# One ring of six PSUM banks for scores, maxima and all later stages of a decoder layer, and a schedule of its own for the last batch

## Chip, cores and metric

One core of one Trainium2 chip runs the whole kernel in one launch. The metric is device time in microseconds (us). The engines are TensorE (PE in the profile, its weight loads PEld), VectorE (DVE), ScalarE (ACT), GpSimd (POOL) and SyncE (SP), which issues the DMAs. Each engine works through its own list of instructions in the order in which it is written, and waits for others by semaphores. TensorE writes only to PSUM, which has eight banks of 128 partitions by 512 fp32 columns.

## What is computed

Four batches of 512 positions of width 128 go through one decoder layer. Sixteen heads have a width of 8.

```python
x = x + attn(layernorm(x))          # causal, with a power-law decay added to the scores
x = x + xattn(layernorm(x), ctx)    # 77 context positions, masked by batch
x = x + ffn(layernorm(x))           # shared expert + the best 2 of 8 experts
# attn: scores = Q K^T / sqrt(8) + decay; softmax; times V; times Wo
# ffn:  routed = sum over the 2 chosen of w_e * (silu(x Wg_e) * (x Wu_e)) Wd_e
```

## The kernel before

Attention and cross-attention first compute each row's maximum and then the exponentials of the transposed scores with that maximum taken off inside the matmul. To keep fp32 accuracy with bf16 operands, queries and keys are split into three bf16 parts each, written to DRAM and read back as stacks of 125 rows (`Qs`, `Ks`, `Qx`, `Kx_all`). The maxima go the same way: VectorE reduces each tile of scores to negated maxima (`s_max`, `c_max`), GpSimd splits them into parts, TensorE turns them, ScalarE copies them to `mxT` or `mxxT`, and SyncE sends them by DMA into the last three rows of `Qs` or `Qx`.

The work of a batch is laid out in **slots of four steps**. `run_slots` walks through 12 slots for each batch `s`: these hold the scores of self-attention (`s_scores`, `s_exp`, the decay by `s_decay` on GpSimd or, for two tiles in ten, on VectorE, and `s_values`). Beside them runs a unit `u`, the batch before: its cross-attention in its slots 0 to 11 and its experts in slots 12 to 17, these beside the batch after the next. Tables for each engine (`PE_AT`, `ACT_AT`, `DVE_AT`, `POOL_AT`, `SP_AT`, `MAX_AT`, `X_MAX`, `X_SCORES`) say at which slot and step an engine's list gets which piece. So a table sets only the order within each list; what starts when is then settled by the waits.

The last batch (`TAIL`, number 3) has no batch behind it. It is cut into two halves of 256 positions, the units `(3, 0)` and `(3, 1)`, "first half" and "second half" below. They take every second place of the same tables, the second half `LAG = 2` slots behind the first. The experts of batch 2 run beside their beginning.

**PSUM.** A `Ring` hands out banks in turn: `use` makes TensorE wait until the bank's last user has been read ("freed"). There are three rings of two banks: `sc` for scores of self-attention, `m` for its maxima, projections and transposes, and `cb` for all of cross-attention and experts. The second half of the last batch works in `m`. Two single banks hold the sums of `s_values` (`sa`) and of `c_values` and the experts' outputs (`xa`).

Of the kernel before, what the change touches and what calls it, by code (L numbers as in the profile page):

```python
# [13 lines left out]
P = 128  # L14
B = 4
# [36 lines left out]
LAG = 2  # L52
# [8 lines left out]
X_SCORES = [(8, 1), (8, 1), (8, 2), (8, 2), (8, 3), (8, 3), (9, 0), (9, 0), (9, 1), (9, 2), (9, 2), (10, 0), (10,  # L61
# [11 lines left out]
DVE_AT = dict(tail=(8, 0), stats=(2, 2), project=(5, 3), mask=(2, 0), context=(4, 3), heads=(1, 1), result=(2, 1),  # L73
# [6 lines left out]
             rows={0: (11, 0), 1: (1, 3), 2: (4, 3), 3: (7, 3)}, store=(16, 1))  # L80
# [67 lines left out]
def x_max_at(u):  # L148
    return X_MAX[0::2] if in_two(u) else X_MAX


def x_scores_at(u):
    return X_SCORES[0::2] if in_two(u) else X_SCORES

# [5 lines left out]
def run_slots(slot):  # L160
    for s in range(B):
        for i in range(SLOTS):
            slot(i, s=s, us=[(i + SLOTS * n, (s - 1 - n, 0)) for n in range(min(s, 2))])
    for i in range(2 * SLOTS):
        slot(i, us=[(i, (TAIL, 0)), (i - LAG, (TAIL, 1)), (i + SLOTS, (TAIL - 1, 0))])

# [24 lines left out]
def decoder_layer(nc, x, ctx_in, mask, w, bias_cols, bias_rows, wgu, wd, gate, squares, decay, sel, iota,  # L191
# [5 lines left out]
    with ctx:  # L197
# [161 lines left out]
        m_ready, m_free = sem("m_ready"), [sem("m_free0"), sem("m_free1")]  # L359
        sc_ready, sc_free = sem("sc_ready"), [sem("sc_free0"), sem("sc_free1")]  # L360
# [15 lines left out]
        c_ready, c_free = sem("c_ready"), [sem("c_free0"), sem("c_free1")]  # L376
# [14 lines left out]
        def _(pe):  # L391
# [55 lines left out]
            def s_scores(b, t):  # L447
# [7 lines left out]
                last.then_inc(sc_ready, 1)  # L455
# [19 lines left out]
            def s_tail(b):  # L475
                pe.wait_ge(sa_free[0], sa.emptied((b, 0)))
                ps = use(cb, ("tail", b))
                turn(ps, lambda t: Nh[:, 0, P * t:P * t + P]).then_inc(c_ready, 1)
# [26 lines left out]
            def output_bias():  # L505
# [3 lines left out]
                mm(ps[:, 0:P], bv_b[:, :], w_sb[:, WO, :]).then_inc(c_ready, 1)  # L509

            def context():
# [4 lines left out]
                last.then_inc(c_ready, 1)  # L516

            def context_keys():
                pe.wait_ge(cb.freed("ctx"), cb.emptied("ctx"))
                ps = use(cb, "kx")  # L520
                mm(ps[:, 0:B * NK], w_sb[:, WXK, :], cT[:, :]).then_inc(c_ready, 1)

            def context_values():
# [3 lines left out]
                last.then_inc(c_ready, 1)  # L527
# [139 lines left out]
            def slot(i, s=None, us=()):  # L667
                for j in range(STEPS):
# [29 lines left out]
                    for iu, u in us:  # L698
                        at_ = (iu, j)
                        for n, place in enumerate(x_max_at(u)):  # L700
                            if at_ == place:
                                c_max(u, n)
                        for v, place in enumerate(PE_AT["c_values"]):
                            if at_ == place:
                                c_values(u, v)
                        for t, place in enumerate(x_scores_at(u)):
                            if at_ == place:
                                c_score(u, t)
                        if at_ == PE_AT["last"] and not u[1]:
                            s_values(u[0], SLOTS - 1)  # L710
                        if at_ == PE_AT["heads"]:
                            s_heads(u)
                        if at_ == PE_AT["at"]:
                            s_at(u)
                        if at_ == PE_AT["out"]:
                            s_out_proj(u)
                        if at_ == PE_AT["c_norm"]:
                            c_norm(u)
                        if at_ == PE_AT["c_queries"]:
                            c_queries(u)  # L720
                        if at_ == PE_AT["c_turn"]:
                            c_max_turn(u)
                        for half in x_halves(u):
                            if at_ == PE_AT["c_tail"][half]:
                                c_tail(u, half)
                        if at_ == PE_AT["e_in"]:
                            experts_in(u)
                        if at_ == PE_AT["logits"]:
                            logits(u)
                        if at_ == PE_AT["e_turn"]:  # L730
                            weights(u)
                        for c in range(FC - 1):
                            if at_ == PE_AT["wt"][c]:
                                expert_weight(u, c)
                        for c in range(FC):
                            if at_ == PE_AT["expert"][c]:
                                expert(u, c)
                        for c in range(FC):
                            if at_ == PE_AT["y"][c]:
# [929 lines left out]
```

## Time and profile before

| | |
|---|---|
| time, median of 3 runs | 495.88 us (493.72 to 497.27) |
| profiled execution, whole time | 497.95 us |
| profiled execution, span of its instructions | 496.2 us |
| busy: TensorE, VectorE, GpSimd, ScalarE | 68%, 54%, 47%, 40% of the span |
| mean granted TensorE clock | 0.876 |

The busy shares say that no engine is full. The whole time is 1.75 us longer than the span, which runs from the first instruction to the last. The granted clock is given as a share of 2.4 GHz; 0.5 is the lower of its two levels, 1.2 GHz.

### The profile page before, as it was taken

How to read it: one execution, taken by the hardware profiler on the slowest of the kernel's cores; microseconds unless marked ns; L12 is line 12 of the kernel's file. 1: busy time of each engine (PE TensorE's matmuls, PEld its weight loads, DVE VectorE, ACT ScalarE, POOL GpSimd, SP SyncE). 2: the span in 40 equal slices, each digit the busy share in tenths (PEclk: the TensorE clock that was granted, in tenths of full speed). 3: DMA queues.
4: the chain of work that ended last, by engine and by line, in shares of the span. 5: the costliest groups of instructions: out<-in, count | busy, mean ns of one | idle time of the engine just before them, and what ended most of it. 6: DMA issues, size and time to landing. Idle time of an engine off the chain costs nothing.

```text
span 496.2 us, 6852 instructions
## 1 busy us (share of the span) xinstructions
PE 339.7 (68%) x2307; PEld 172.1 (35%) x2338; DVE 268.0 (54%) x650; ACT 198.6 (40%) x387; POOL 233.5 (47%) x316
## 2 busy tenths in 40 slices
PE   2257678377766788676787977777767567456685
PEld 1113243123324323343353333334522334332363
DVE  4255648256637754577567637675741356521464
ACT  2103455145551576344344754452368222125210
POOL 7544776677762755464156556632666311001100
PEclk9756989799978999789898997999999759859589
DMA  1595106405052403100524013005000001320000
GB/s 50 132 148 135 65 22 133 88 1 96 23 122 86 86 2 70 26 25 1 128 87 99 2 47 51 3 0 127 23 7 0 3 0 38 76 37 4 0 3 19
DMA packets 19845, 25.62 MB, mean 52 GB/s; under 512 B 2327, under 2 KB 18107, under 8 KB 18515
## 3 DMA queue, kind: packets, MB, share of 16 engines
q1 hardware_dynamic: 19019, 24.50, 22.4%
q10 hardware_dynamic: 792, 0.69, 0.5%
q8 instruction: 19, 0.31, 0.3%
q14 instruction: 15, 0.12, 0.1%
HBM read 18.65 MB, written 6.01 MB: 50 GB/s over the span
## 4 chain that ended last, share of the span: by engine, by line
PE 36%; DVE 21%; DMA 8%; issue 8%; ACT 7%; POOL 5%; SPq 1%; ACTq 0%; POOLq 0%; DVEq 0%
PE bank L393 32%; DVE mx L1330 6%; DMA Qx<-qx_scr 4%; DVE mxx L1444 4%; ACT Px L1172 2%; DMA Ks<-k_scr 2%; PE bank L482 2%; DMA qx_scr<-qx_part 1%; POOL Ps L958 1%; DVE Ps L1338 1%; POOL rstdx L934 1%; ACT xe L1139 1%; DVE ga L1525 1%; ACT th L1197 1%; PE bank L402 1%
## 5 line engine op out<-in xcount | busy, mean ns | idle before, releaser
L958 POOL TENSOR_TENSOR Ps<-Ps,dec 128x512 f32<-128x512 f32 x128 | 161.3, 1278 | 92.0 <-ACT Ps L1107 91.9
L1330 DVE TENSOR_REDUCE mx<-bank 128x1 f32<-128x384 f32 (+3 forms) x176 | 107.4, 636 | 81.5 <-PE bank L393 80.8
L1107 ACT ACTIVATE Ps<-bank 128x512 f32<-128x512 f32 x128 | 74.6, 594 | 93.8 <-PE bank L393 74.6
L393 PE MATMUL bank<-Ks,Qs 125*128 125x128 bf16 (+3 forms) x256 | 68.0, 328 | 8.0 <-DMA Ks<-k_scr 7.5
L393 PE MATMUL bank<-Qs,Ks 128*128 128x384 bf16 (+3 forms) x240 | 55.2, 307 | 20.2 <-DVE Ps L1338 18.3
L393 PE MATMUL bank<-diag_b,id_b 128*128 128x128 bf16 (+2 forms) x168 | 43.2, 257 | 33.7 <-DVE mx L1330 13.7
L393 PE MATMUL bank<-xeT,wgu_sb 128*128 128x512 f32 (+1 forms) x100 | 47.4, 593 | 9.7 <-DVE hm L1537 3.6
L393 PE MATMUL bank<-Ps,Vs 128*32 128x256 f32 (+3 forms) x512 | 48.0, 471 | 0.0
L393 PEld LDWEIGHTS bank<-diag_b,id_b 128*128 128x128 bf16 x176 | 17.6, 100 | 77.8 <-DVE mx L1330 36.8
L1172 ACT ACTIVATE Px<-bank 77x512 f32<-77x512 f32 x64 | 35.4, 589 | 22.0 <-PE bank L393 19.9
L1338 DVE TENSOR_TENSOR Ps<-bank,dec 128x512 f32<-128x512 f32 x32 | 22.0, 686 | 34.1 <-ACT bank L1111 33.3
L1444 DVE TENSOR_REDUCE mxx<-bank 128x5 f32<-128x385 f32 (+1 forms) x48 | 26.0, 577 | 22.6 <-PE bank L393 22.3
L393 PEld LDWEIGHTS bank<-Qs,Ks 128*128 128x128 bf16 x256 | 22.6, 102 | 44.5 <-DVE Ps L1338 25.4
L1197 ACT ACTIVATE th<-bank 128x512 f32<-128x512 f32 (+1 forms) x25 | 12.8, 510 | 41.7 <-PE bank L393 41.7
L393 PE MATMUL bank<-Kx_all,Qx 125*128 125x77 bf16 x256 | 17.6, 213 | 16.1 <-DMA Qx<-qx_scr 10.8
L393 PEld LDWEIGHTS bank<-Ks,Qs 125*128 125x128 bf16 x256 | 25.6, 105 | 7.8 <-issue 1.9
L393 PEld LDWEIGHTS bank<-xeT,wgu_sb 128*128 128x128 f32 x100 | 19.4, 219 | 21.0 <-DVE hm L1537 10.4
L393 PE MATMUL bank<-Qx,Kx_all 128*128 128x512 bf16 (+1 forms) x76 | 21.9, 356 | 5.4 <-ACT Px L1172 3.7
L1111 ACT ACTIVATE bank<-bank 128x512 f32<-128x512 f32 x32 | 18.8, 587 | 12.3 <-PE bank L393 11.3
L393 PEld LDWEIGHTS bank<-wd_sb,hm 128*128 128x128 f32 x160 | 21.5, 201 | 5.6 <-issue 3.2
L393 PE MATMUL bank<-wd_sb,hm 128*128 128x128 f32 x160 | 22.3, 285 | 1.1 <-DVE hm L1522 1.1
L393 PEld LDWEIGHTS bank<-Kx_all,Qx 125*128 125x128 bf16 x256 | 13.1, 106 | 24.1 <-issue 13.8
(153 smaller groups left out, 438.4 us busy)
## 6 DMA issues: line engine op xcount, KB each, us to landing
Qs<-q_scr SPq DMA_DIRECT2D x21, 192.0 KB
Qx<-qx_scr SPq DMA_DIRECT2D x9, 384.0 KB
Ks<-k_scr SPq DMA_DIRECT2D x14, 128.0 KB
Ks<-k_scr SPq DMA_DIRECT2D x7, 192.0 KB
q_scr<-q_part SPq DMA_DIRECT2D x3, 384.0 KB, 2.5
k_scr<-k_part SPq DMA_DIRECT2D x3, 384.0 KB, 2.5
qx_scr<-qx_part SPq DMA_DIRECT2D x3, 384.0 KB, 2.5
Qx<-qx_scr SPq DMA_DIRECT2D x6, 192.0 KB
```

The source lines that it names most:

```text
L393: return pe.matmul(dst, lhsT, rhs, start=start, stop=stop, skip_group_check=True)
L402: last = pe.transpose(ps[:, P * t:P * t + P], src(t), id_f[:, :])
L482: last = pe.transpose(ps[:, P * t:P * t + P], src(t), id_f[:, :])
L934: pool.tensor_tensor(r, r, half_, ALU.pow).then_inc(steps, 1)
L958: pool.tensor_tensor(Ps[:, t % TPG, :], Ps[:, t % TPG, :], dec[:, kind_of(t), :], ALU.mult).then_inc(dec_pool, 1)
L1107: act.activation(Ps[:, t % TPG, :], sc.bank((b, t))[:, :], ACT.Exp, scale=SCALE)\
L1111: act.activation(sc.bank((b, t))[:, :], sc.bank((b, t))[:, :], ACT.Exp, scale=SCALE)\
L1172: act.activation(Px[0:NK, t % 8, :], r.bank(key)[0:NK, :], ACT.Exp, scale=SCALE)\
L1197: act.activation(th[:, c % 2, cols], src, ACT.Tanh, scale=0.5).then_inc(tanh_done[u[1]], 1)
L1330: dve.tensor_reduce(mx[:, qt, g:g + k], m.bank(key)[:, 0:k * w_].rearrange("p (h k) -> p h k", k=w_), axis=AX_X, op=ALU.max, negate=True). ...
L1338: dve.tensor_tensor(Ps[:, t % TPG, :], sc.bank((b, t))[:, :], dec[:, kind_of(t), :], ALU.mult).then_inc(sc.freed((b, t)), 1)
L1444: dve.tensor_reduce(mxx[:, qt, h:h + k], r.bank(key)[:, 0:k * NK].rearrange("p (h k) -> p h k", k=NK), axis=AX_X, op=ALU.max, negate=True) ...
```

## The change

The three rings become one, of banks 0 to 5. `m`, `sc` and `cb` are three names for it, with one semaphore `m_ready` for "written" and one "freed" semaphore for each bank. Every use therefore gets the next of six banks in TensorE's order, whatever stage it belongs to, and waits for the use six places before it. The sums move to banks 6 and 7.

The last batch gets tables of its own (`PE_TAIL` and the like, `TAIL_MAX`, `TAIL_SCORES`). `LAG` is now counted in steps: 4 steps, one slot, where it was two slots. So each piece of the second half stands one slot behind the same piece of the first. In TensorE's list, the second half's queries (`c_queries`) now stand ahead of the first half's maxima (`c_max`), and ScalarE's list has the copy `c_out` of both halves ahead of the scaling `e_norm`. In both halves the experts' first matmuls stand ahead of the routing weights' transposes (`e_turn`).

Three places shift for the other batches: some cross-attention scores by one step, the mask's preparation on VectorE by one step, and SyncE's store of a finished batch from (16, 1) to (17, 1), which is behind the wait for a row of maxima at (4, 3) of the next batch but one (16 - 12 = 4).

```diff
-LAG = 2
+LAG = 4
+LAG_BEFORE = 0
...
-X_SCORES = [(8, 1), (8, 1), (8, 2), (8, 2), (8, 3), (8, 3), (9, 0), (9, 0), (9, 1), (9, 2), (9, 2), (10, 0), (10,
+X_SCORES = [(8, 1), (8, 1), (8, 2), (8, 3), (8, 3), (9, 0), (9, 0), (9, 1), (9, 1), (9, 2), (9, 2), (10, 0), (10,
...
-DVE_AT = dict(tail=(8, 0), stats=(2, 2), project=(5, 3), mask=(2, 0), context=(4, 3), heads=(1, 1), result=(2, 1),
+DVE_AT = dict(tail=(8, 0), stats=(2, 2), project=(5, 3), mask=(2, 1), context=(4, 3), heads=(1, 1), result=(2, 1),
...
-             rows={0: (11, 0), 1: (1, 3), 2: (4, 3), 3: (7, 3)}, store=(16, 1))
+             rows={0: (11, 0), 1: (1, 3), 2: (4, 3), 3: (7, 3)}, store=(17, 1))
+
+
+TAIL_MAX = [(5, 2), (5, 3), (6, 0), (6, 1), (6, 1), (6, 2)]
+TAIL_SCORES = [(8, 0), (8, 2), (8, 2), (8, 3), (9, 0), (9, 1), (10, 0), (10, 2)]
+PE_TAIL = dict(last=(0, 1), heads=(0, 3), at=(1, 2), out=(2, 0), c_norm=(3, 1), c_queries=(3, 3), c_turn=(7, 0),
+               c_values=[(9, 0), (9, 2), (10, 0), (11, 0)], c_tail=[(11, 1), (11, 2)], e_in=(12, 3), logits=(13, 3),
+               e_turn=(15, 0), wt=[(16, 3), (17, 1), (17, 2), (18, 0)],
+               expert=[(13, 3), (14, 2), (15, 0), (15, 2), (16, 0)], y=[(17, 3), (18, 0), (18, 2), (18, 2), (19, 0)])
+ACT_TAIL = dict(last=(0, 2), at=(1, 2), c_norm=(3, 0), c_front=(3, 1), c_queries=(3, 3), c_turn=(7, 0),
+                c_out=[(9, 3), (11, 0)], e_norm=(12, 2), e_in=(13, 0), logits=(13, 2), e_turn=(15, 0),
+                expert=[(14, 0), (14, 3), (15, 1), (15, 3), (16, 1)])
+DVE_TAIL = dict(heads=(1, 1), result=(2, 1), c_project=(4, 0), c_tail=[(11, 3), (12, 0)], routing=(13, 1),
+                combine=(13, 3), expert=[(14, 0), (14, 3), (15, 1), (15, 3), (16, 1)],
+                wt=[(17, 0), (17, 1), (17, 2), (18, 0)], y=(19, 0))
+POOL_TAIL = dict(c_norm=(2, 1), c_split=(6, 3), e_norm=(12, 2), e_split=(13, 2))
+SP_TAIL = dict(queries=(3, 1), c_rows=(6, 3), store=(18, 2))
...
-    for i in range(2 * SLOTS):
-        slot(i, us=[(i, (TAIL, 0)), (i - LAG, (TAIL, 1)), (i + SLOTS, (TAIL - 1, 0))])
+    for i in range(3 * SLOTS):
+        slot(i, us=[(0, 0, (TAIL, 0)), (LAG, 0, (TAIL, 1)),
+                    (LAG_BEFORE - STEPS * SLOTS, STEPS * SLOTS, (TAIL - 1, 0))])
+
+
+def places(i, j, us):
+    for start, first, u in us:
+        step = STEPS * i + j - start
+        if step >= first:
+            yield divmod(step, STEPS), u
...
-        m_ready, m_free = sem("m_ready"), [sem("m_free0"), sem("m_free1")]
-        sc_ready, sc_free = sem("sc_ready"), [sem("sc_free0"), sem("sc_free1")]
+        m_ready, m_free = sem("m_ready"), [sem(f"m_free{i}") for i in range(6)]
...
-        sc = Ring(bank[0:2], sc_ready, sc_free)
-        m = Ring(bank[2:4], m_ready, m_free)
-        sa = Ring(bank[4:5], None, sa_free)
-        cb = Ring(bank[5:7], c_ready, c_free)
+
+        m = sc = cb = Ring(bank[0:6], m_ready, m_free)
+        sa = Ring(bank[6:7], None, sa_free)
         xa = Ring(bank[7:8], None, xa_free)
...
-                    for iu, u in us:
-                        at_ = (iu, j)
+                    for now, u in places(i, j, us):
+                        table = PE_TAIL if in_two(u) else PE_AT
```

The last edit is the same for every engine, and all waits on `sc_ready` and `c_ready` become waits on `m_ready`.

## Rows read from the trace of the kernel before

**Rows 1.** Stretches: engines' busy us (x instructions), granted clock (PEclk), DMA share, GB/s.

```profile
280.00:300.00 20.00, 16.64 (x130) 6.46 (x131) 9.59 (x19) 12.60 (x25) 12.10 (x14) 1.00 0.23 47
...
460.00:480.00 20.00, 14.53 (x54) 10.24 (x54) 11.27 (x57) 4.67 (x13) 3.04 (x12) 0.61 0.00 1
```

**Rows 2.** Who TensorE waited for, whole run: us in total, times, longest.

```profile
PE bank L393 <- DVE Ps L1338: 18.3, 18, 1.8
PE bank L393 <- DVE mx L1330: 13.7, 25, 2.8
...
PE bank L482 <- ACT xe L1139: 10.3, 4, 5.1
```

**Rows 3.** Timeline of TensorE, one batch: start, us, instruction, [idle before <- releaser].

```profile
273.03 0.39 PE L393 MATMUL bank<-Qs,Ks 128*128 128x256 bf16 x2 [0.74 <-DVE Ps L1338]
...
290.42 0.39 PE L393 MATMUL bank<-Qx,Kx_all 128*128 128x512 bf16 x1 [0.74 <-ACT Px L1172]
...
292.92 0.28 PE L393 MATMUL bank<-diag_b,id_b 128*128 128x256 bf16 x1 [0.85 <-ACT mxT L1060]
...
326.25 0.63 PE L482 MATMUL bank<-id_f,xn 128*128 128x128 f32 x4 [1.34 <-DVE ga L1525]
...
330.27 1.10 PE L393 MATMUL bank<-xnT,w_sb 128*128 128x512 f32 x2 [0.49 <-DVE ga L1525]
...
344.36 1.12 PE L393 MATMUL bank<-xeT,wgu_sb 128*128 128x512 f32 x2 [0.67 <-DVE hm L1537]
```

**Rows 4.** Timelines of TensorE and VectorE, the same batch, other waits.

```profile
265.03 0.23 PE L393 MATMUL bank<-diag_b,id_b 128*128 128x128 bf16 x1
...
267.02 0.39 PE L393 MATMUL bank<-Qs,Ks 128*128 128x384 bf16 x2 [1.08 <-DVE Ps L1338]
...
297.55 0.22 PE L393 MATMUL bank<-diag_b,id_b 128*128 128x128 bf16 x1
...
298.39 0.49 DVE L1346 TENSOR_TENSOR atx<-bank,denx 128x128 f32<-128x128 f32 x2
...
313.36 0.39 PE L393 MATMUL bank<-Qs,Ks 128*128 128x256 bf16 x2 [1.57 <-DVE Ps L1338]
...
317.69 0.40 PE L643 MATMUL bank<-id_b,comb_part 128*128 128x128 bf16 x4 [1.49 <-POOL comb_part L968]
```

**Rows 5.** Timelines of SyncE and TensorE around a stored batch.

```profile
350.07 0.73 SPq L818 DMA_DIRECT2D Qs<-mxT  x1
...
352.52 0.38 PE L393 MATMUL bank<-diag_b,id_b 128*128 128x512 bf16 x1 [1.47 <-DMA Qs<-mxT]
```

**Rows 6.** Timelines of TensorE and SyncE, queries of the last batch.

```profile
420.18 2.07 PE L393 MATMUL bank<-xeT,wgu_sb 128*128 128x512 f32 x4
...
427.03 0.67 PE L393 MATMUL bank<-xnT,w_sb 128*128 128x256 f32 x2
...
429.80 0.36 SPq L843 DMA_DIRECT2D qx_scr<-qx_part  x1
...
439.04 0.88 PE L393 MATMUL bank<-Kx_all,Qx 125*128 125x77 bf16 x11 [6.61 <-DMA Qx<-qx_scr]
```

**Rows 7.** Timeline of TensorE, the last batch's second half to the end.

```profile
448.80 0.83 PE L393 MATMUL bank<-Qx,Kx_all 128*128 128x256 bf16 x6 [1.21 <-DMA Qx<-mxxT]
...
457.91 0.44 PE L482 MATMUL bank<-id_f,xe 128*128 128x128 f32 x2 [2.79 <-ACT xe L1139]
...
461.21 1.12 PE L402 MATMUL bank<-id_f,Nh 128*128 128x128 f32 x4 [0.76 <-ACT Nh L1060]
...
464.41 2.02 PE L393 MATMUL bank<-xeT,wgu_sb 128*128 128x256 f32 x4
...
467.90 0.69 PE L482 MATMUL bank<-id_f,xe 128*128 128x128 f32 x2 [1.48 <-ACT xe L1139]
...
484.57 1.13 PE L393 MATMUL bank<-xeT,wgu_sb 128*128 128x256 f32 x4 [1.34 <-DVE hm L1522]
```

**Rows 8.** Groups of the page: busy us, mean ns of one; idle before.

```profile
L1172 ACT ACTIVATE Px<-bank 77x512 f32<-77x512 f32 x64 | 35.4, 589 | 22.0 <-PE bank L393 19.9
```

More of the change, by code:

```diff
@@ L705, in slot @@
                                 c_values(u, v)
                         for t, place in enumerate(x_scores_at(u)):
-                            if at_ == place:
+                            if now == place:
                                 c_score(u, t)
-                        if at_ == PE_AT["last"] and not u[1]:
+                        if now == table["last"] and not u[1]:
                             s_values(u[0], SLOTS - 1)
-                        if at_ == PE_AT["heads"]:
+                        if now == table["heads"]:
@@ L874, in slot @@
                             stacks_in(s, 1)
-                    for iu, u in us:
-                        if (iu, j) == SP_AT["queries"]:
+                    for now, u in places(i, j, us):
+                        table = SP_TAIL if in_two(u) else SP_AT
+                        if now == table["queries"]:
                             x_queries(u)
@@ L885, in slot @@
                             x_keys()
-                    for iu, u in us:
-                        if (iu, j) == SP_AT["c_rows"]:
+                    for now, u in places(i, j, us):
+                        table = SP_TAIL if in_two(u) else SP_AT
+                        if now == table["c_rows"]:
                             c_max_rows(u)
-                    for iu, u in us:
-                        if (iu, j) == SP_AT["store"]:
+                    for now, u in places(i, j, us):
+                        table = SP_TAIL if in_two(u) else SP_AT
+                        if now == table["store"]:
                             store_y(u)
@@ L1229, in slot @@
                                 context_keys()
-                    for iu, u in us:
-                        at_ = (iu, j)
+                    for now, u in places(i, j, us):
+                        table = ACT_TAIL if in_two(u) else ACT_AT
                         for t, place in enumerate(x_scores_at(u)):
-                            if at_ == place:
+                            if now == place:
                                 c_exp(u, t)
-                        if at_ == ACT_AT["last"] and not u[1]:
+                        if now == table["last"] and not u[1]:
@@ L1244, in slot @@
                             c_queries(u)
[L1245 removed]
+                        if now == table["c_turn"]:
                             c_max_row(u)
                         for half in x_halves(u):
[L1248 removed]
+                            if now == table["c_out"][1 if in_two(u) else half]:
                                 c_out(u, half)
[L1250 removed]
+                        if now == table["e_norm"]:
@@ L1576, in slot @@
                                 context_values()
-                    for iu, u in us:
-                        at_ = (iu, j)
+                    for now, u in places(i, j, us):
+                        table = DVE_TAIL if in_two(u) else DVE_AT
                         for n, place in enumerate(x_max_at(u)):
-                            if at_ == place:
+                            if now == place:
                                 c_max(u, n)
-                        if at_ == DVE_AT["heads"]:
+                        if now == table["heads"]:
                             s_heads(u)
-                        if at_ == DVE_AT["result"]:
+                        if now == table["result"]:
                             s_result(u)
                             c_stats(u)
-                        if at_ == DVE_AT["c_project"]:
+                        if now == table["c_project"]:
                             c_front(u)
                         for half in x_halves(u):
-                            if at_ == DVE_AT["c_tail"][half]:
+                            if now == table["c_tail"][half]:
                                 c_tail(u, half)
```

112 lines of the change are left out of this document (55 added, 57 removed).

## Prediction

> **What bounds the kernel now.** I read the stretches first. Even in the middle of a batch, with the clock granted in full (1.00, 2.4 GHz), TensorE works 16.64 of 20 us and no other engine more than 12.6 [rows 1]. So nothing is full, and the time lies in waits. The list of TensorE's waits comes next: 18.3 us in 18 waits on VectorE's decayed score tiles and 13.7 us in 25 waits on its maxima are waits for a bank, while the 10.3 us for the scaled `xe` are a wait for data [rows 2]. The timeline then says which of these a larger ring can take away. It falls into two parts with different limits: the batches, up to about 388 us, and the last batch's own end, where a stretch shows TensorE at 14.53 us of 20 though the granted clock is down at 0.61, between its two levels [rows 1].
>
> **The batches: a ring of six instead of pairs.** Rows 3 are six waits of one batch, 258 to 356 us, in which the bank two places back in its own pair was still unread while TensorE had nothing else allowed. Together 0.74 + 0.74 + 0.85 + 1.34 + 0.49 + 0.67 = 4.8 us [rows 3]. In each of them the use six places back, counted in TensorE's order over all rings, had been read by then, so I credit all six.
>
> Not every bank wait can be credited. The longest wait on a maximum, 2.8 us [rows 2], came while VectorE was doing the tail of cross-attention, the residual and its statistics; more banks don't make VectorE earlier. At 313.36 TensorE waited 1.57 us for a decayed tile, but the next thing that holds up the batch is the routing weights' transpose at 317.69, which waits for a chain through VectorE and GpSimd (1.49 us), and that chain does not start earlier. The 1.08 us at 267.02 lie where VectorE reduces tile after tile [rows 4]. I leave these at nothing; the upper bound below holds them.
>
> The ring also costs something that the pairs did not. Banks now come round in TensorE's order, so a tile that is read late blocks what comes six uses on. The tile whose decay ended just before 267.02 would hold up the maximum that started at 265.03, 2.0 us; the tail transpose of cross-attention that VectorE read until 298.39 + 0.49 = 298.88 would hold up the maximum that started at 297.55, 1.3 us, and the second tail transpose another in the same way [rows 4]. VectorE is busy then, so only its restart counts: one matmul (0.39 us at 267.02) and a handover, which I estimate at 0.6 us in each of the three places [rows 4]. Net, 4.8 - 1.8 = 3.0 us a batch. The time up to 388 us holds four batches, some 97 us each, and the first has no batch before it running beside it; I count three and a third: **10 us**. The bounds: nothing, if the blocking takes all that the larger ring gives, and 32 us, if both large groups of bank waits vanish whole (18.3 + 13.7) [rows 2]. I stay near the lower end because the row nearest to most of these waits is the one at 313.36, whose gain a chain behind it swallows [rows 4].
>
> **The store on SyncE.** SyncE sends a row of maxima at 350.07, right after a store of a finished batch for which it had waited, and TensorE waits 1.47 us for that row [rows 5]. The store now stands behind the row in SyncE's list. Nobody waits for a store except a later write of `x2`, slots on. I take **1.5 us**, once; the bounds are 0 (the row is ready only just before) and 3 (a second batch has the same order, so far without a wait). The mask's five small VectorE instructions and the shifted scores have slots of other work before anyone needs them: nothing, and a fraction of a microsecond if that cover were gone.
>
> **The last batch: queries.** The second half's `c_queries` ran at 427.03, behind the first half's first maxima, and these had waited for the first half's `Qx`. From there the path is fixed: 2.77 us to the write at 429.80, and 9.24 us from the write through DRAM to the maxima at 439.04, for which TensorE sat idle 6.61 us [rows 6]. The two DMA trips thus ran one after the other. Now the second half's `c_queries` (step 3 x 4 + 3, and 4 later: 19) stands ahead of the first half's maxima (step 22), in the same step as the last group of batch 2's gate and up matmuls and ahead of it; that group ran at 420.18 [rows 6]. So 427.03 - 420.18 = 6.85, **7 us**, and everything behind the second half's `Qx` moves with it. Below, 4: both halves' loads lie in SyncE's queue and may slow each other, and the pieces moved ahead lengthen TensorE's work before them. Above, 9: both halves' queries stand behind experts whose bank waits (1.34 at 326.25 in the batch before) get shorter [rows 3].
>
> **The last batch: from `Qx` to the end.** The second half's tail transpose came at 461.21, 12.4 us after its first scores at 448.80, though eight exponentials of 589 ns are 4.7 us [rows 7, 8]: the copy ahead of it stood on ScalarE behind the scaling for which TensorE waited 2.79 us at 457.91 [rows 7]. With the copy ahead of the scaling I take 4.7 + 1.8 for sums, copy and handovers, 6.5 instead of 12.4, so 5.9 us for this path. Then TensorE becomes the limit. From the second half's `xeT` at 467.90 to the last instruction (496.2) are 28.3 us; in the new order nearly all expert work of both halves lies behind that point, since it moves more than the first half's. The gate and up matmuls are ten groups of 1.13 us at full clock (484.57) and 2.02 at half (464.41), 11 to 20 us [rows 7]; down projections, weights and logits I put at as much as the 11 again. That is 22 us or more in place of 28.3 less the wait at its start, 1.48, so the room there is some 5 us and not all usable. Of both I count **4.5**, with bounds 0 (TensorE's work, at half clock, fills what the path gives) and 8. Bank waits such as 1.34 us at 484.57, where the second half's pair was full, are in it [rows 7].
>
> **Sum.** 10 + 1.5 + 7 + 4.5 = 23. The profiled execution took 497.95 us (span 496.2, and 1.75 around it), so 475 us; it lies 2.07 above the median of 495.88, and I predict **473 us** for the median.
>
> **The rivals.**
> - *Only the end gets faster.* The batches are bound by VectorE and by the chain through GpSimd, so the ring term is nil: 495.88 - 13 = 483, and up to 491 if the last terms come small. For it: rows 4. Against: in rows 3 nothing but the bank was missing. 16%, with 484 to 491 as its place.
> - *TensorE leads everything.* The bank waits vanish whole, 32 us instead of 10: 473 - 22 = 451 (445 to 462). For it: 16.64 of 20 us busy at full clock [rows 1]. Against: the waits for `xe` and for the routing stay [rows 2, 4]. 14%.
> - *Slower: the oldest of six blocks all.* On a single ring a score tile that waits for ScalarE or VectorE stops maxima and projections that had banks of their own. The price, if the waits credited above only move and VectorE has to idle for the new ones: 2.0 + 1.3 + 1.3 = 4.6 us a batch [rows 4], and about as much again at the expert tiles, which are read late too: 9.2 a batch, 30 in all, less the 13 that stay: 495.88 + 17 = 513. It decides from 13 / 3.3 = 4 us a batch. Against it: VectorE, which frees those banks, is working then. 7%.
> - *Slower by the clock.* The granted clock is 1.00 between 280 and 300 us, waits of 0.74 and 0.85 us included, and 0.61 where waits of 1.48 to 2.79 us follow each other [rows 1, 3, 7]. If shorter but more frequent waits on one ring brought such a stretch into each batch, 16.64 us of work would take up to 16.64 x (1 / 0.61 - 1) = 10.6 us more [rows 1], 35 in all: 473 + 35 = 508. 2%. The Trainium skill ("TensorE: Matmul & The Clock Gate", section "A second HAM failure mode: psum-queue depth-cycling") describes such a case: cycling through PSUM banks leaves TensorE idle between groups so often that its clock swings between the levels. By that rule the time would be this rival's; the trace does not bear it out, as the clock held through the waits on pairs of banks [rows 1, 3].
> - *It does not do what it says.* The second half's DMA still ends behind the first half's and no earlier than now, or the ring loses in the batches what the end gives: 491 to 500. 5%.
>
> **How the numbers follow.** My forecast, 462 to 484, gets 56%. The range goes from the ring term near its upper bound (28 instead of 10) to the ring term at nothing with small end terms (10 + 3 + 4 less): 455 to 490. It leaves out the two slower cases, the last one and the lowest part of the second. A measurement of this kernel tells about 1% (5 us) from no change: faster by more 0.86, within it 0.05, slower 0.09.
>
> **What would show it.** In the profile after, the waits on decayed tiles and maxima fall from 32 us to about half; a long wait stays behind the tail transposes; SyncE sends the row of maxima before the store; the second half's write of queries comes before the first half's maxima, and the 6.61 us wait is all but gone; the time from 388 us to the end shrinks by some 11 us, and its granted clock rises. I am wrong if the batches take as long as before or under 90 us each, or if the second half's maxima wait as long as before.

## The result and the profile after

The changed kernel took 472.86 us (median of 4 runs, 466.68 to 473.47), the kernel before 495.06 us beside it on the same chip (4 runs, 493.72 to 497.27). The ratio is 0.9522, 95% interval 0.9447 to 0.9598. On two other chips the same kernel came to 0.9386 (0.9317 to 0.9455) and 0.9442 (0.9400 to 0.9483). Some runs of a program fall into a slower state, and the ratios are taken without them. So the change is worth 4 to 6.8%, and the forecast of 473 us lies on the first median. The terms of the sum did not come out that well.

The profiled execution took 466.68 us (span 464.9, granted clock 0.875) and was the shortest of its kernel: the others on that chip took 472.23 to 473.47 us at clocks of 0.855 to 0.862. So its span is some 6 us short of a typical one. Below I compare stretches, and name the two other traces of the same kernel where they differ.

First the list of TensorE's waits after the change (us in total, times, longest):

```profile
PE bank L466 <- POOL mx_part L994: 24.6, 14, 3.3
...
PE bank L416 <- DMA Qx<-qx_scr: 11.9, 4, 5.7
PE bank L505 <- ACT xe L1167: 11.4, 4, 5.1
PE bank L416 <- DVE Ps L1366: 10.4, 7, 2.1
...
PE bank L416 <- DMA Ks<-k_scr: 8.4, 1, 8.4
...
PE bank L416 <- DVE mx L1358: 4.3, 6, 1.7
```

The waits for a bank on decayed tiles and maxima fell from 18.3 + 13.7 = 32.0 us [rows 2] to 10.4 + 4.3 = 14.7, about half, as forecast. At the top now stands a wait that was far down the list before: TensorE waits for GpSimd to split the maxima into parts, 24.6 us in 14 waits, where the list of before has

```profile
PE bank L443 <- POOL mx_part L968: 6.8, 7, 2.0
```

That is a wait for data, and a bank does not help it. (The 8.4 us for `Ks` are not new. The list of before has 19.5 us in two waits there; the longer one, 12.0 us at the start of the kernel, stands under another name after the change, with 11.7 us.)

Next the timeline of TensorE after the change. The first four rows lie in the batches, the others in the last batch's end.

```profile
115.21 1.07 PE L416 MATMUL bank<-Ps,Vs 128*32 128x512 f32 x8
...
208.72 0.61 PE L466 MATMUL bank<-id_b,mx_part 128*128 128x128 bf16 x4 [1.84 <-POOL mx_part L994]
...
258.39 0.23 PE L416 MATMUL bank<-diag_b,id_b 128*128 128x128 bf16 x1 [2.07 <-DVE Ps L1366]
...
289.10 0.23 PE L416 MATMUL bank<-diag_b,id_b 128*128 128x128 bf16 x1 [1.22 <-DVE atx L1374]
...
379.12 0.44 PE L505 MATMUL bank<-id_f,Nh 128*128 128x128 f32 x2 [0.72 <-ACT Nh L1088]
...
406.13 0.60 PE L416 MATMUL bank<-xnT,w_sb 128*128 128x256 f32 x2
...
412.22 1.30 PE L416 MATMUL bank<-Kx_all,Qx 125*128 125x77 bf16 x32 [0.76 <-DMA Qx<-qx_scr]
419.20 0.87 PE L416 MATMUL bank<-Kx_all,Qx 125*128 125x77 bf16 x11 [5.68 <-DMA Qx<-qx_scr]
...
427.89 0.61 PE L416 MATMUL bank<-Qx,Kx_all 128*128 128x256 bf16 x4 [0.71 <-DMA Qx<-mxxT]
...
437.70 0.66 PE L425 MATMUL bank<-id_f,Nh 128*128 128x128 f32 x4 [0.71 <-ACT Nh L1088]
...
444.12 0.64 PE L505 MATMUL bank<-id_f,xe 128*128 128x128 f32 x2
```

The row at 258.39 is the cost that I had read ahead: a maximum stands behind a decayed tile that holds the bank six uses back. At 289.10 it stands behind a tail transpose that VectorE has not read. The second half's queries run at 406.13, ahead of the first half's maxima at 412.22. But the second half's maxima still wait 5.68 us for their `Qx`.

Two rows mark points that are the same work in every kernel here: the first sums of `s_values` of batch 1 (before 120.13, after 115.21), and the transpose of `Nh` that opens the last batch's end (before 388.37, after 379.12). They cut the span in three. From the second point on, the stages before and after are (before: [rows 6, 7]; 388.37 and 496.2 are its trace's):

| last batch, second half | before | after | gain |
|---|---|---|---|
| opening transpose to maxima | 388.37 to 439.04: 50.7 | 379.12 to 419.20: 40.1 | 10.6 |
| maxima to scores | to 448.80: 9.8 | to 427.89: 8.7 | 1.1 |
| scores to tail transpose | to 461.21: 12.4 | to 437.70: 9.8 | 2.6 |
| tail transpose to `xeT` | to 467.90: 6.7 | to 444.12: 6.4 | 0.3 |
| `xeT` to the end of the span | to 496.2: 28.3 | to 464.9: 20.8 | 7.5 |

The two other traces of the changed kernel, after_again and after_third, differ in one stage. From the scores to the tail transpose they take 11.8 and 11.4 us, so that only 0.6 and 1.0 us are gained; the granted clock there is 0.81 and 0.84 in them and 1.00 in the trace above. From the opening transpose to the maxima they take 40.9 and 40.8 us, and from `xeT` to the end 20.8 both.

Last, the stretches: busy us (x instructions) of TensorE, its weight loads, VectorE, ScalarE and GpSimd, then granted clock, DMA share, GB/s. Two of before, the whole last end and the part from the second half's `xeT`:

```profile
388.00:494.00 106.00, 66.42 (x379) 42.31 (x380) 47.24 (x166) 27.91 (x63) 11.60 (x40) 0.77 0.09 20
468.00:493.90 25.90, 19.72 (x92) 14.73 (x92) 13.25 (x45) 4.28 (x12) 0.83 (x4) 0.85 0.02 6
```

and the same two of after, with the batches' part ahead of them:

```profile
0.00:379.00 379.00, 266.46 (x1928) 137.98 (x1958) 218.82 (x486) 169.16 (x325) 221.53 (x276) 0.89 0.27 62
...
379.00:462.80 83.80, 59.11 (x379) 41.35 (x380) 45.39 (x165) 27.41 (x63) 11.62 (x40) 0.82 0.12 25
...
443.70:462.80 19.10, 16.94 (x96) 14.30 (x94) 14.45 (x57) 4.81 (x14) 1.67 (x8) 0.91 0.03 8
```

The end runs the same 379 matmuls. Its time outside them falls from 39.6 to 24.7 us, and the matmuls themselves from 66.4 to 59.1. In the two other traces the matmuls take 62.6 and 61.8 us, and the granted clock of the end is 0.76, no higher than before.

### The profile page after: what moved, and what is told of

Its sections match the earlier page's. It is cut to its first block, busy times and chain, and to the rows that moved or that the text cites. A ratio compares the mean times of both kernels' runs of the same rounds, so it can differ in the third digit from the quotient of the medians.

```text
span 464.9 us, 6852 instructions
## 1 busy us (share of the span) xinstructions
PE 325.6 (70%) x2307; PEld 179.3 (39%) x2338; DVE 264.2 (57%) x650; ACT 196.6 (42%) x387; POOL 233.1 (50%) x316
## 3 DMA queue, kind: packets, MB, share of 16 engines
q1 hardware_dynamic: 19019, 24.50, 23.7%
## 4 chain that ended last, share of the span: by engine, by line
PE 35%; DVE 18%; DMA 11%; issue 8%; POOL 8%; ACT 5%; SPq 1%; ACTq 0%; POOLq 0%; DVEq 0%
PE bank L416 31%; DVE mx L1358 5%; DMA Qx<-qx_scr 5%; POOL Ps L984 4%; DVE mxx L1472 3%; DMA Ks<-k_scr 2%; DMA qx_scr<-qx_part 2%; PE bank L505 1%; DMA Qx<-mxxT 1%; ACT xe L1167 1%; POOL rstdx L960 1%; ACT Ps L1135 1%; PE bank L466 1%; DVE statsx L1321 1%; ACT Px L1200 1%
## 5 line engine op out<-in xcount | busy, mean ns | idle before, releaser
L1358 DVE TENSOR_REDUCE mx<-bank 128x1 f32<-128x384 f32 (+3 forms) x176 | 105.5, 635 | 75.9 <-PE bank L416 75.4
L1135 ACT ACTIVATE Ps<-bank 128x512 f32<-128x512 f32 x128 | 73.0, 596 | 80.1 <-PE bank L416 75.2
L416 PE MATMUL bank<-Ks,Qs 125*128 125x128 bf16 (+3 forms) x256 | 66.0, 331 | 9.0 <-DMA Ks<-k_scr 8.4
L416 PE MATMUL bank<-Ps,Vs 128*32 128x256 f32 (+3 forms) x512 | 51.0, 499 | 0.9 <-DVE Ps L1366 0.9
L416 PE MATMUL bank<-xeT,wgu_sb 128*128 128x512 f32 (+1 forms) x100 | 42.5, 559 | 8.0 <-DVE hm L1557 4.9
L1472 DVE TENSOR_REDUCE mxx<-bank 128x5 f32<-128x385 f32 (+1 forms) x48 | 25.3, 575 | 19.5 <-PE bank L416 19.5
L416 PEld LDWEIGHTS bank<-xeT,wgu_sb 128*128 128x128 f32 x100 | 19.6, 212 | 17.7 <-issue 8.0
L416 PE MATMUL bank<-Kx_all,Qx 125*128 125x77 bf16 x256 | 15.7, 213 | 12.7 <-DMA Qx<-qx_scr 11.9
L466 PE MATMUL bank<-id_b,mx_part 128*128 128x128 bf16 x64 | 7.2, 243 | 24.6 <-POOL mx_part L994 24.6
L1088 ACT ACTIVATE mxT<-bank 12x512 bf16<-12x512 bf16 x16 | 9.3, 583 | 32.1 <-PE bank L466 32.1
L416 PE MATMUL bank<-Px,Vx 128*32 128x512 f32 (+1 forms) x160 | 18.1, 529 | 6.6 <-ACT Nh L1088 3.9
L416 PEld LDWEIGHTS bank<-Ps,Vs 128*32 128x32 f32 x512 | 12.7, 117 | 24.1 <-issue 19.3
```

Of the source, the lines that this page charges most:

```text
L416: return pe.matmul(dst, lhsT, rhs, start=start, stop=stop, skip_group_check=True)
L466: ins = pe.transpose(ps[:, P // 2 * t:P // 2 * (t + 1)].bitcast(BF16), mx_part[:, t].rearrange("p i h -> p (i h)"), id_b[:, :])
L1088: return act.activation(dst, src, ACT.Copy)
L1135: act.activation(Ps[:, t % TPG, :], sc.bank((b, t))[:, :], ACT.Exp, scale=SCALE)\
L1358: dve.tensor_reduce(mx[:, qt, g:g + k], m.bank(key)[:, 0:k * w_].rearrange("p (h k) -> p h k", k=w_), axis=AX_X, op=ALU.max, negate=True). ...
L1472: dve.tensor_reduce(mxx[:, qt, h:h + k], r.bank(key)[:, 0:k * NK].rearrange("p (h k) -> p h k", k=NK), axis=AX_X, op=ALU.max, negate=True) ...
```

## Experiments

Every kernel was timed beside the kernel before. The table gives the ratio with its interval. From each one's profiled execution come TensorE's waits for the split of the maxima, and two times: when the last batch's opening transpose ran ("batches up to") and from there to the end of the span ("end").

| kernel | median us | ratio (95%) | split waits, us | batches up to | end |
|---|---|---|---|---|---|
| before | 495.06 | 1 | 6.8 | 388.4 | 107.8 |
| after | 472.86 | 0.9522 (0.9447 to 0.9598) | 24.6 | 379.1 | 85.8 |
| after_again | 469.11 | 0.9386 (0.9317 to 0.9455) | 24.9 | 379.4 | 88.4 |
| after_third | 470.13 | 0.9442 (0.9400 to 0.9483) | 23.6 | 381.1 | 88.2 |
| ring_only | 484.72 | 0.9719 (0.9663 to 0.9774) | 23.6 | 380.5 | 103.2 |
| sched_only | 477.30 | 0.9582 (0.9517 to 0.9647) | 7.5 | 384.3 | 90.3 |
| lag8 | 479.19 | 0.9602 (0.9545 to 0.9659) | 23.7 | 383.6 | 95.1 |
| norm_ahead | 474.65 | 0.9541 (0.9501 to 0.9581) | 24.3 | 380.4 | 93.0 |
| old_experts | 478.50 | 0.9635 (0.9574 to 0.9696) | 22.8 | 381.3 | 95.2 |
| store_back | 471.71 | 0.9505 (0.9465 to 0.9546) | 24.2 | 380.2 | 87.5 |
| split_early | 461.51 | 0.9256 (0.9190 to 0.9322) | 14.5 | 372.3 | 88.3 |
| turn_later | 464.06 | 0.9366 (0.9329 to 0.9403) | 16.3 | 370.9 | 83.9 |
| split_turn | 457.84 | 0.9199 (0.9172 to 0.9227) | 11.8 | (379.1) | (85.4) |
| pairs_split_turn | 475.58 | 0.9559 (0.9520 to 0.9597) | 5.3 | 383.4 | 90.8 |

The profiled executions of turn_later (456.56 us) and split_turn (466.34 us) were the shortest and the longest of theirs. The first's times are read as a lower end, and of the second's only the waits. The ratio of turn_later is not that of its median (464.06 of 498.21 us would be 0.931), and it isn't clear of the one of after_again; so no gain of turn_later alone is read from the times. For scatter: after, after_again, after_third, lag8, norm_ahead and old_experts have the same tables up to the last batch, and their "batches up to" goes from 379.1 to 383.6, mean 380.8. The two kernels with the new places on pairs of banks, sched_only and pairs_split_turn, have 384.3 and 383.4.

**The two parts alone.** ring_only has the ring with all tables of before; sched_only has all new tables with the three pairs of banks. The two diffs are against the changed kernel, as are all below.

```diff
-LAG = 4
+LAG = 8
...
-DVE_AT = dict(tail=(8, 0), stats=(2, 2), project=(5, 3), mask=(2, 1), context=(4, 3), heads=(1, 1), result=(2, 1),
+DVE_AT = dict(tail=(8, 0), stats=(2, 2), project=(5, 3), mask=(2, 0), context=(4, 3), heads=(1, 1), result=(2, 1),
...
-             rows={0: (11, 0), 1: (1, 3), 2: (4, 3), 3: (7, 3)}, store=(17, 1))
+             rows={0: (11, 0), 1: (1, 3), 2: (4, 3), 3: (7, 3)}, store=(16, 1))
...
+PE_TAIL, ACT_TAIL, DVE_TAIL, POOL_TAIL, SP_TAIL = PE_AT, ACT_AT, DVE_AT, POOL_AT, SP_AT
...
```

```diff
...
-        m = sc = cb = Ring(bank[0:6], m_ready, m_free)
+        sc = Ring(bank[0:2], sc_ready, sc_free)
+        m = Ring(bank[2:4], m_ready, m_free)
+        cb = Ring(bank[4:6], c_ready, c_free)
...
```

> The ring of six banks alone: the last batch has its old places, two slots apart, and the store, the mask and the scores of cross-attention stand where they stood. Theory A (the prediction's terms): 10 us less than before in the batches, spread over them at 3 us each, so about 485 us against 495. Theory B (what the profile after suggests): some 5 us are gained before 60 us and nothing much in the middle of the batches, since TensorE's waits move from banks to the split of the maxima on GpSimd; 487 to 490 us. Rival C (the ring is what made the last batch faster too): 478 us or less.

> The new tables, the new places of the last batch and the moved store on the three old pairs of banks. Theory A: 13 us less than before (1.5 + 7 + 4.5), 482 us. Theory B: the last batch's end gives more than that, 15 to 20 us, so 475 to 480 us. Rival C (the order is worth little without the larger ring): under 6 us less, 489 us or more.

> The changed kernel once more, for a second profile. The median of its runs was 472.9 us while its profiled run took 466.7. If the profiled run was only a faster one of the same kind, this one lies at 470 to 474 us, and the difference sits in the stretches where the granted clock is at half.

By ratio the ring alone gives 2.8% (14 us) and the new places alone 4.2% (21 us); both together 6.1% (30 us) on that chip. So ring_only took the time of its theory A, and sched_only that of its theory B; after_again came just under its range. Beside the one trace of before, the ring's gain lies in the batches (388.4 to 380.5) and partly at the end (107.8 to 103.2), that of the places mostly at the end (107.8 to 90.3). But sched_only too reaches the opening transpose 4.1 us earlier than before. With the new places in, the ring is worth 8.2 us on that chip (477.30 to 469.11), and the traces put only some 3 us of it into the batches (383.8, the mean of the two on pairs, against 380.8). The waits for the split rise with the ring alone (23.6 us) and not with the places alone (7.5).

**Undoing parts of the last batch's order.** lag8 puts the second half back to two slots behind the first, norm_ahead puts the scaling back ahead of the second half's copy, and old_experts gives the experts of both halves their places of before, in all engines' tables.

```diff
-LAG = 4
+LAG = 8
```

> The changed kernel with the second half of the last batch two slots behind the first, as before, instead of one. Theory A: this gives back the 7 us of the queries, and little else: 480 us. Rival: the overlap of the queries is not what counts, since TensorE still waits 5.7 us for them in the profile after; then it stays within 3 us of the changed kernel.

```diff
-                c_out=[(9, 3), (11, 0)], e_norm=(12, 2), e_in=(13, 0), logits=(13, 2), e_turn=(15, 0),
+                c_out=[(9, 3), (11, 0)], e_norm=(11, 3), e_in=(13, 0), logits=(13, 2), e_turn=(15, 0),
```

> The changed kernel with the first half's scaling of xe ahead of the second half's copy of its sums on ScalarE, as in the old order. Theory A (the prediction's step): the copy then waits for the scaling, which waits for VectorE and GpSimd, and the second half's tail transpose comes some 4 to 6 us later, 3 to 5 us in all. Rival D: TensorE is the limit by then, so less than 1 us.

```diff
+for new, old in ((PE_TAIL, PE_AT), (ACT_TAIL, ACT_AT), (DVE_TAIL, DVE_AT), (POOL_TAIL, POOL_AT), (SP_TAIL, SP_AT)):
+    for name in ("e_norm", "e_in", "logits", "e_turn", "wt", "expert", "y", "routing", "combine", "e_split", "store"):
+        if name in old:
+            new[name] = old[name]
```

> The changed kernel with the experts of the last batch at their old places: scaling, routing, the routing weights' transposes ahead of the experts' matmuls, expert weights, down projections and the store. The second half stays one slot behind the first. Theory B (the last batch's gain beyond the queries comes from the experts' new order, which lets TensorE work on through the routing): 5 to 8 us slower than the changed kernel. Rival D (it comes from the queries' overlap and the larger ring, whatever the experts' order): within 2 us of it.

Beside after_again (88.4, the same chip for lag8 alone) the end grows by 6.7 us with lag8, 4.6 with norm_ahead and 6.8 with old_experts. The two others ran on a chip without a run of the changed kernel, and the ends of its three traces differ by 2.6 us among themselves; so the 4.6 and 6.8 us are good to some 2 or 3 us; by ratio norm_ahead isn't clear of the first measurement of the changed kernel. Each trace shows the waits behind it. TensorE in lag8:

```profile
421.79 0.40 PE L583 MATMUL bank<-id_b,mxx_part 128*128 128x128 bf16 x2 [4.16 <-POOL mxx_part L994]
428.32 0.88 PE L416 MATMUL bank<-Kx_all,Qx 125*128 125x77 bf16 x11 [6.14 <-DMA Qx<-qx_scr]
```

The first half's split and the second half's load are waited for one after the other. In the changed kernel the load's wait covers the split. From the opening transpose to these maxima lag8 takes 44.7 us, 3.8 more than after_again; the rest of the 6.7 us lies behind them. TensorE in norm_ahead:

```profile
444.34 0.76 PE L425 MATMUL bank<-id_f,Nh 128*128 128x128 f32 x4 [3.82 <-ACT Nh L1088]
450.31 1.02 PE L416 MATMUL bank<-gate_sb,xeT 128*128 128x8 f32 x4 [4.79 <-ACT xeT L1088]
```

and ScalarE beside it, which waits for the first half's statistics on GpSimd with the second half's finished copy behind it, then for the second half's with the first half's `xeT` behind that:

```profile
442.93 0.88 ACT L1167 ACTIVATE xe<-x,nmrx,rstdx 128x128 f32<-128x128 f32 x2 [3.19 <-POOL nmrx L962]
443.71 0.57 ACT L1088 ACTIVATE Nh<-bank 128x512 f32<-128x512 f32 x1
449.11 0.88 ACT L1167 ACTIVATE xe<-x,nmrx,rstdx 128x128 f32<-128x128 f32 x2 [4.83 <-POOL nmrx L962]
```

TensorE in old_experts, behind the second half's `xeT` at 448.03:

```profile
450.76 0.40 PE L672 MATMUL bank<-id_b,comb_part 128*128 128x128 bf16 x2 [2.04 <-POOL comb_part L1000]
458.06 0.39 PE L672 MATMUL bank<-id_b,comb_part 128*128 128x128 bf16 x2 [2.31 <-POOL comb_part L1000]
```

With the transposes of the routing weights ahead of the experts' matmuls, TensorE waits 2.04 + 2.31 = 4.35 us for them, with ready work behind. From `xeT` to the end are 476.5 - 448.03 = 28.5 us, as before (28.3), against 20.8 in the changed kernel. sched_only, with the new order on pairs of banks, needs 22.1 us there, and ring_only, with the old order on the ring, 25.1: most of the gain of this stage goes with the experts' order, and the ring has a part in it.

**Where the ring's gain in the batches went.** In the changed kernel, GpSimd's and VectorE's timelines ahead of TensorE's wait at 208.72:

```profile
198.19 0.68 DVE L1358 TENSOR_REDUCE mx<-bank 128x1 f32<-128x512 f32 x1
...
201.45 1.27 POOL L984 TENSOR_TENSOR Ps<-Ps,dec 128x512 f32<-128x512 f32 x1 [0.49 <-ACT Ps L1135]
206.38 1.27 POOL L984 TENSOR_TENSOR Ps<-Ps,dec 128x512 f32<-128x512 f32 x1 [3.66 <-ACT Ps L1135]
207.59 0.20 POOL L988 CAST mx_part<-mx 128x16 bf16<-128x16 f32 x1
...
208.44 0.22 POOL L994 TENSOR_TENSOR mx_part<-mx_r,mx_part 128x16 bf16<-128x16 f32 x1
```

The last maximum of the group was there at 198.19 + 0.68 = 198.87. GpSimd began to split it 8.7 us later, because a decay stood ahead in its list and waited 3.66 us for ScalarE's tile. So I moved the split ahead of such a decay (split_early), or put TensorE's and ScalarE's turn one step later (turn_later), or both (split_turn), and gave both moves to sched_only as well (pairs_split_turn).

```diff
-POOL_AT = dict(split={0: (10, 3), 1: (1, 3), 2: (4, 0), 3: (7, 3)}, norm=(3, 3), bias=(5, 3), clear=(8, 3),
+POOL_AT = dict(split={0: (10, 1), 1: (1, 1), 2: (4, 0), 3: (7, 2)}, norm=(3, 3), bias=(5, 3), clear=(8, 3),
```

> The changed kernel with three of the four splits of maxima placed earlier in GpSimd's list, ahead of one or two decays. Theory B (with six banks TensorE waits for this split, 24.6 us in 14 waits, where it waited for banks before): those of the second group fall away, 3 to 6 us less than the changed kernel. Rival E (the waits are for VectorE's last maximum, not for the split's place): within 1.5 us of it, or slower by the decays that now come later.

```diff
-PE_AT = dict(values=(1, 2, 3), turn={0: (11, 0), 1: (2, 0), 2: (5, 0), 3: (8, 0)}, ...
+PE_AT = dict(values=(1, 2, 3), turn={0: (11, 1), 1: (2, 1), 2: (5, 1), 3: (8, 1)}, ...
-ACT_AT = dict(turn={0: (11, 0), 1: (2, 0), 2: (5, 0), 3: (8, 0)}, ...
+ACT_AT = dict(turn={0: (11, 1), 1: (2, 1), 2: (5, 1), 3: (8, 1)}, ...
```

> The changed kernel with the transposes of the split maxima one step later in TensorE's and ScalarE's lists, so that TensorE does the maxima or projections of that step first. Theory B: up to half of the 24.6 us of waits for the split are covered, 4 to 10 us less than the changed kernel. Rival F (the row of maxima then reaches the scores too late, and the wait only moves once more): within 1.5 us of it, with the wait showing on the DMA of the row.

> The changed kernel with both moves at once: GpSimd's split of a group of maxima ahead of the decay that waits for ScalarE (steps (10, 1), (1, 1), (4, 0), (7, 2)), and TensorE's and ScalarE's turns of the maxima one step later. Theory: in the batches, TensorE's waits for the split (24.6 us in the changed kernel, 14.5 with the split alone, 16.3 with the later turn alone) have one cause, that GpSimd's split comes too late, and each move takes what the other leaves, so they add in part: waits for the split under 8 us, time 452 to 459. Rival: both moves only use the same 5 to 8 us, and what is left are waits for the DMA of the rows of maxima, which a later turn makes later: 459 to 466, with those waits above 6 us.

> The new order of the last batch, the earlier split and the later turn, all on the three pairs of banks. Theory (the ring makes the split the next bound, and only then is it worth something to move it): with pairs TensorE waits only 7.5 us for the split, so the two moves give at most 3 us beside the new order on pairs (477.3): 473 to 480, and 15 us or more above the same moves on the ring. Rival (the place of the split costs the same with pairs, where the waits on banks only cover it): the moves give as much as on the ring, 9 to 15 us: 462 to 468.

> The changed kernel again, beside the other three on the same chip, as the time they are compared with: 466 to 474, the ratio to the kernel before 0.94 to 0.96. If it comes lower than 464 or higher than 476, comparisons across chips of under 5 us tell nothing.

The same group in split_early, GpSimd's timeline:

```profile
200.08 1.27 POOL L984 TENSOR_TENSOR Ps<-Ps,dec 128x512 f32<-128x512 f32 x1 [0.48 <-ACT Ps L1135]
201.29 0.20 POOL L988 CAST mx_part<-mx 128x16 bf16<-128x16 f32 x1
...
203.69 1.27 POOL L984 TENSOR_TENSOR Ps<-Ps,dec 128x512 f32<-128x512 f32 x1 [1.33 <-ACT Ps L1135]
```

The split runs before the late decay, and the batches end at 372.3 where the changed kernel's mean is 380.8. turn_later ends them at 370.9, in its shortest run. split_early's gain, 461.51 us against medians of 469.11 to 472.86, is more than the 3 to 6 us of its theory. split_turn is the fastest version: 457.84 us against 470.13 for after_third on the same chip, a ratio of 0.9199 / 0.9442 = 0.974 between them. Its time was as the theory of adding moves had it (452 to 459), its waits were not: in its profile, which is of its longest run, 11.8 us for the split stay, and the waits for the rows of maxima are up to 6.1 us, as the rival had it. How the two moves share the gain stays open.

pairs_split_turn decides the other question. On pairs both moves are worth 0.9582 to 0.9559, which is nothing that these intervals can tell (477.30 and 475.58 us); on the ring, on the chip of pairs_split_turn, they give 12.3 us (470.13 to 457.84). With both moves in, the ring is worth 17.7 us on that chip (475.58 to 457.84), where it was worth 8.2 without them. In pairs_split_turn TensorE waits 35.9 us for decayed tiles and maxima, in sched_only 30.9, while the waits for the split fall from 7.5 to 5.3. With pairs the waits for banks covered the late split. The ring took the cover away.

**The store.**

```diff
-             rows={0: (11, 0), 1: (1, 3), 2: (4, 3), 3: (7, 3)}, store=(17, 1))
+             rows={0: (11, 0), 1: (1, 3), 2: (4, 3), 3: (7, 3)}, store=(16, 1))
```

> The changed kernel with SyncE's store of a finished batch back at (16, 1), ahead of the row of maxima at (4, 3). Theory: the row of maxima waits for the store again, once some 1.5 us, in this run's time 0 to 3 us more than the changed kernel, which its interval can hardly tell from nothing; the row is then sent right behind a store, and TensorE's waits for a row of maxima grow by 1 to 2 us. Rival: on the ring TensorE waits for the split and not for the store; the batches' ends come earlier or later than the row needs, and neither the waits nor the time change.

SyncE's timeline in store_back:

```profile
341.23 0.40 SPq L886 DMA_DIRECT2D out<-x  x1
341.67 0.73 SPq L841 DMA_DIRECT2D Qs<-mxT  x1
```

and after the change:

```profile
338.13 0.73 SPq L841 DMA_DIRECT2D Qs<-mxT  x1
339.57 0.40 SPq L886 DMA_DIRECT2D out<-x  x1
```

The store is back in front of the row. But TensorE in store_back waits for the `Qx` of cross-attention meanwhile, and its first score tile behind the row starts without a wait:

```profile
342.13 0.55 PE L416 MATMUL bank<-Kx_all,Qx 125*128 125x77 bf16 x11 [1.66 <-DMA Qx<-qx_scr]
...
344.44 0.39 PE L416 MATMUL bank<-Ks,Qs 125*128 125x128 bf16 x4
```

Its waits for rows of maxima, 4.6 us in three here, lie elsewhere: 3.3 of them near 41 us, where no batch has yet been stored, the rest under 0.7 each. The times, 471.71 and 470.13 us, have overlapping ratios. On the ring the store's place is worth nothing that shows.

## Why the prediction was right, and where it was not

**The mechanism of the batches was right, its size was not.** Forecast: 10 us from the ring and 1.5 from the store, 11.5 to the opening transpose. Measured: 388.37 to a mean of 380.83, 7.5 us, with 4.8 to 9.3 in single traces. About half of it comes before the first sums of batch 1 (120.13 to 115.21, 115.76 and 116.28), and there sched_only, whose rings are those of before, is at 117.92 too: part of it is the scatter of the one trace of before. Against the two traces with the new places on pairs only 3 of the 7.5 us are left for the ring. The named costs are there. The maximum behind the decayed tile, for which I had 2.0 us of blocking, waits 2.07; the one behind the tail transpose, for which I had 1.3, waits 1.22. What failed is that I asked only whether VectorE and ScalarE would free a bank in time, and not who delivers the next piece of data on time. GpSimd's split of the maxima comes late in the order of GpSimd's list, and TensorE's waits for it grew by 24.6 - 6.8 = 17.8 us. With the split moved, the batches end 16 us earlier than before (388.4 to 372.3). So the waits for banks were there as forecast, and the gain from removing them, 10 us, is the term that was mis-sized.

**The store, 1.5 us, was nothing on the ring.** With the pairs the waits for rows do vanish: 2.8 us for rows of maxima in the list of before, 0.2 in sched_only. On the ring TensorE is held up by other data ahead of that row (in store_back by `Qx`, until 342.13).

**The queries, 7 us, were right as a step.** Undoing the lag costs 6.7 us at the end on the same chip, though only 3.8 of it ahead of the second half's maxima. (Its median is 10.1 us higher; 4.2 of this lie ahead of the opening transpose, where the lists are the same.) The path up to the second half's maxima gained 10.6, and 9.8 in the two other traces, more than my upper bound of 9. The rest lies ahead of the queries: the first half's maxima too come sooner after the opening transpose (before 425.74 - 388.37 = 37.4 us, after 33.1). But I was wrong that the 6.61 us wait [rows 6] would be all but gone. It is 5.68 us, not far from the "as long as before" that I had named as a sign of being wrong. SyncE writes the queries 21 us earlier than at 429.80 [rows 6]:

```profile
408.89 0.36 SPq L866 DMA_DIRECT2D qx_scr<-qx_part  x1
```

So everything shifts, but the way through DRAM stays (10.3 us from the write to the maxima, 9.2 before), and TensorE runs out of work while it lasts.

**From `Qx` to the end was mis-sized, 4.5 us forecast, 11.5 measured** (1.1 + 2.6 + 0.3 + 7.5 in the table of stages), and 9.7 and 9.8 in the two other traces. Two errors stand against each other. The path through ScalarE was to fall from 12.4 to 6.5 us; it fell to 9.8 in the shortest run and to 11.8 and 11.4 in the others, though norm_ahead has the copy's order at some 4.6 us over all. And then "TensorE becomes the limit, 22 us or more" was a floor that was not there. The groups of TensorE behind the second half's `xeT` in the changed kernel (busy us, mean ns):

```profile
L416 PE MATMUL bank<-xeT,wgu_sb 128*128 128x256 f32 x38 | 10.8, 431 | 0.0
L416 PE MATMUL bank<-wd_sb,hm 128*128 128x128 f32 x40 | 5.5, 283 | 1.5 <-DVE hm L1565 1.5
L416 PE MATMUL bank<-combT,sel_b 128*128 128x256 bf16 x8 | 1.9, 273 | 0.0
```

The work is where I had put it: of the 40 gate and up matmuls 36 stand behind that point, and the 38 that are counted from 443.5 us on take 10.8 us, the 11 of the forecast. But the rest, which I put at "as much as the 11 again" without a row, is less, and groups overlap: all of it is 16.94 us busy in 19.10. The granted clock was 0.91 there, against 0.85 before. Old places for the experts alone bring the 28 us back; the clock is then 0.72, with the two waits for routing weights in the stretch. The forecast that the whole end's clock rises holds in one trace of three (0.77 before, then 0.82, 0.76 and 0.76). I had read the wait for routing weights in the batches [rows 4] and not asked the same of the end.

**The sum.** Forecast 23 us; by the traces 7.5 in the batches and 107.8 - 87.5 = 20.3 at the end (87.5 is the mean of the three traces), some 28; by medians 22 to 30. The batches were 4 us too high and the end 9 too low, so the closeness of 473 to the first median is partly errors that cancel.

**The rivals.** "Only the end gets faster": ring_only speaks against it, with 14 us by ratio of which its end has 4.6; but the ring's own part of the gain in the batches may be as small as 3 us. "TensorE leads everything" did not come: with the bank waits halved, TensorE waits for the split. "Slower, the oldest of six blocks all": the blocking is as priced and pays for itself. "Slower by the clock" has a true part. Stretches from 120 us to the opening transpose, sched_only and after_again (columns as above):

```profile
120.00:384.28 264.28, 202.43 (x1504) 97.78 (x1503) 156.26 (x361) 129.98 (x250) 144.30 (x186) 0.94 0.22 48
120.00:379.40 259.40, 201.27 (x1500) 102.20 (x1499) 154.92 (x360) 127.19 (x246) 141.89 (x181) 0.91 0.21 49
```

In this part the granted clock is 0.94 in all three traces with pairs (before, sched_only, pairs_split_turn) and 0.90 or 0.91 in all eight with the ring and the split at its old place. With the split moved it is 0.93 in split_early and turn_later, and 0.90 in split_turn's longest run. So the ring goes with a lower clock, but nothing like the 35 us of this rival comes of it: TensorE's busy time is 202.43 us on pairs and 201.27 on the ring, for nearly the same matmuls (on the ring up to 205.5, in lag8), and the batches end earlier. Whether the longer waits for the split bring the clock down was not tested apart from the ring. The Trainium skill ("TensorE: Matmul & The Clock Gate", section "A second HAM failure mode: psum-queue depth-cycling") describes a kernel that cycles through PSUM banks and whose clock swings between its levels as TensorE idles between groups, at a cost in throughput. The trace agrees in the direction, 0.94 to 0.91, and shows little or no such cost.

## What to carry to other kernels

Joining small rings of buffers into one large one removes waits for space, and the next late piece of data is what you get instead: look for what the removed waits were hiding, above all small steps that stand behind a waiting instruction on an engine that seems idle, and move these in the same change (here 12 us more). When you put a floor under a stage, sum rows for all of it and allow for their overlap and a clock that may rise. In a tail with nothing beside it, the order in which an engine's list meets its waits is worth as much as buffers: undoing one of three reorderings cost 4.6 to 6.8 us, and the ring alone gave 4.6 us there, each by single traces.

## What I had not expected of the hardware

The time of one and the same program moves with the clock that TensorE is granted, more so after the change. The kernel before stayed between 0.872 and 0.880 over seven runs on one chip (495.69 to 500.02 us). after_third took 466.99 us at 0.886, 469.17 at 0.875, 471.59 at 0.861 and 471.09 at 0.857. But the clock does not settle the time: split_turn took 457.71 us at 0.888 and 459.53 at 0.896. Why the same order of instructions lands at other clocks in other runs is left open.
